# Order of VectorE's work at a map's end: the side item's evacuation ahead of the inverted sums

**Trace summary.** One profiled execution on the slowest core, in us unless ns is written; L12 is line 12 of the kernel. 1 busy time (PEld: TensorE's weight loads), 2 busy tenths in 40 slices (PEclk: granted clock), 3 DMA queues, 4 the chain that ended last, 5 costly groups with the idle time before them and its releaser, 6 DMA issues.

```text
span 2343.5 us, 64367 instructions; the slowest of 8 cores (2329.6 to 2343.5 us)
## 1 busy us (share of the span) xinstructions
PE 2019.1 (86%) x23499; PEld 831.9 (35%) x23728; DVE 918.8 (39%) x1852; ACT 2053.5 (88%) x2312; POOL 454.0 (19%) x515
## 2 busy tenths in 40 slices
PE   4759889998899998999978888989899889998847
PEld 2533333433334433334333333423343333433324
DVE  5732553334533345433322224323443333432344
ACT  4639889998899998989999999999999999999901
POOL 5853443114441133421100000000000000100000
PEclk9979999999999999999999999999999999999977
DMA  9551122021102111222461131112311113110110
GB/s 241 171 100 26 38 42 42 22 51 39 47 22 41 33 49 26 58 50 60 91 131 42 42 96 42 42 22 51 114 42 43 42 57 105 42 42 13 40 57 36
DMA packets 59000, 137.72 MB, mean 59 GB/s; under 512 B 12960, under 2 KB 33856, under 8 KB 52560
## 3 DMA queue, kind: packets, MB, share of 16 engines
q1 hardware_dynamic: 31136, 86.33, 14.8%
q0 software_dynamic: 27568, 47.27, 8.3%
HBM read 112.54 MB, written 33.59 MB: 62 GB/s over the span
## 4 chain that ended last, share of the span: by engine, by line
PE 56%; ACT 21%; DVE 9%; issue 8%; DMA 3%; POOL 2%; DVEq 0%; ACTq 0%; POOLq 0%; SPq 0%
ACT pt L1196 19%; PE psS L665 19%; PE psX L681 12%; PE psZ L698 7%; PE psP L607 5%; PE psP L599 4%; DVE zq L919 3%; PE psP L746 2%; DMA wv_s<-wv 2%; PE psP L711 2%; PE psP L734 1%; PE pn L746 1%; ACT zb L1175 1%; DVE zt L923 1%; DMA wk_s<-wk 1%
## 5 line engine op out<-in xcount | busy, mean ns | idle before, releaser
L1196 ACT ACTIVATE pt<-psS 128x1024 bf16<-128x1024 f32 x2048 | 1920.4, 1034 | 113.0 <-PE psS L665 107.5
L665 PE MATMUL psS<-Qb,Kb 64*64 64x512 bf16 x8192 | 847.8, 400 | 131.8 <-ACT pt L1196 102.8
L681 PE MATMUL psX<-pt,Vb 64*64 64x512 bf16 x4096 | 614.8, 387 | 0.3 <-ACT pt L1196 0.3
L681 PE MATMUL psY<-pt,Vb 64*64 64x512 bf16 x4096 | 608.0, 387 | 2.2 <-issue 2.2
L665 PEld LDWEIGHTS psS<-Qb,Kb 64*64 64x64 bf16 x8192 | 269.2, 104 | 845.0 <-issue 826.0
L698 PE MATMUL psZ<-pt,ones_s 128*32 128x512 bf16 x4096 | 318.4, 388 | 0.5 <-ACT pt L1196 0.5
L681 PEld LDWEIGHTS psX<-pt,Vb 64*64 64x64 bf16 x4096 | 249.3, 108 | 101.0 <-issue 21.0
L681 PEld LDWEIGHTS psY<-pt,Vb 64*64 64x64 bf16 x4096 | 227.1, 108 | 2.6 <-issue 2.6
L1281 POOL DMA_DIRECT2D attn_s<-anbuf x32 | 17.9, 559 | 784.2 <-DVE anbuf L955 717.5
L607 PE MATMUL psP<-hT,wk_s 128*128 128x512 bf16 x355 | 111.0, 411 | 39.5 <-DVE tes L835 22.3
L1237 POOL TENSOR_TENSOR Est<-tec,tos 128x512 bf16<-128x512 f32 x48 | 60.8, 1267 | 377.6 <-DVE toc L838 376.5
(11 more groups left out here) (171 smaller groups left out, 1677.5 us busy)
## 6 DMA issues: line engine op xcount, KB each, us to landing
Kb<-K_s SPq DMA_DIRECT2D x192, 128.0 KB, 4.2
Vb<-V_s SPq DMA_DIRECT2D x24, 1024.0 KB, 6.0
xb<-x SPq DMA_DIRECT2D x32, 512.0 KB, 5.8
V_s<-vst POOLq DMA_DIRECT2D x64, 128.0 KB, 2.4
x<-x SPq DMA_DIRECT2D x16, 512.0 KB, 9.1
out<-zb POOLq DMA_DIRECT2D x16, 512.0 KB, 5.0
K_s<-Est POOLq DMA_DIRECT2D x32, 128.0 KB, 2.2
K_s<-Ost POOLq DMA_DIRECT2D x32, 128.0 KB, 2.2
```

The costliest lines, as they stand in the source:

```text
L665: mm = te.matmul(psS[kh * 64:kh * 64 + 64, p * 1024 + hd * 512:p * 1024 + hd * 512 + 512], Kb[ks % 3][r:r + 64, k0:k0 + 64], Qb[u % 3][m][ ...
L681: mm = te.matmul(bank[hd * 64:hd * 64 + 64, :], Vb[vs % 2][r:r + 64, j * 128 + hd * 64:j * 128 + hd * 64 + 64], pt[r:r + 64, p0 + hd * 512 ...
L1196: sc.activation(pt[:, r * 1024:r * 1024 + 1024], psS[:, p * 1024:p * 1024 + 1024], AF.Exp, scale=SCALE).then_inc(s_se, 1)
```

**Starting point.**

| what | value |
|---|---|
| device time, median of 3 runs | 2382.32 us (2341.5 to 2519.37) |
| the profiled execution's own time | 2345.01 us |
| its span on the slowest core | 2343.5 us (cores 2329.6 to 2343.5) |
| ScalarE busy | 2053.5 us, 88% |
| of that the exponentials | 1920.4 us, 2048 of them |
| TensorE matmul busy | 2019.1 us, 86% |
| VectorE busy | 918.8 us, 39% |
| TensorE's share of the chain that ended last | 56% |
| ScalarE's, VectorE's share of it | 21%, 9% |

**Reference program.**

```python
q = rope((x @ Wq)...) * scaling; k = rope((x @ Wk)...); v = (x @ Wv)...
probs = softmax(einsum('bhqd,bhkd->bhqk', q, k))
w = probs[:, :, 0] - lam * probs[:, :, 1]
attn = einsum('bhqk,bhkd->bhqd', w, v)
attn = attn * rsqrt(mean(attn * attn, -1) + EPS) * subln_g * (1 - LAMBDA_INIT)
x = x + attn.transpose(...) @ Wo
x = x + gated_experts(layernorm(x))
```

**Patch.** Inversion and spread move from steps 3 and 35, ahead of the side item's evacuation at 7 and 39, to steps 8 and 40 behind it. The squares and their mean move from step 8 to 16, ScalarE's root from steps 18 and 21 to 22 and 25, and the unit's last product from 27 to 28.

```diff
-ROOT_STEPS = (18, 21)
+ROOT_STEPS = (22, 25)
...
                 take_values(2 * u)
-            if (ls == 3 and u >= 1) or (ls == 35 and u < NU):
-                invert()
-                spread(zq)
             label, lo, hi = part_of(u, ls)
             if label and hi == NCH:
                 take(label)
             slot, b = burst_of(u, ls)
             if b == 2 and tail_slot(u, slot)[0] is not None:
                 after(*tail_slot(u, slot))
+            if (ls == 8 and u >= 1) or (ls == 40 and u < NU):
+                invert()
+                spread(zq)
             if ls == 8 and u >= 1:
                 second_map(u - 1)
+            if ls == 16 and u >= 1:
                 turn_squares(u - 1)
                 mean_square()
             if ls == 40 and u < NU:
...
-            if ls == 27 and u >= 1:
+            if ls == 28 and u >= 1:
                 finish_unit(u - 1)
```

**After the run.** Change in run time: -3.5%.

The changed kernel takes 2262.69 us (median of 4) against 2341.5 and 2348.35 us of the kernel before; the ratio is 0.9648, interval 0.9614 to 0.9682. The forecast was 2283. (The ratio leaves out the two longer runs of before, 2382.32 and 2519.37 us, and one of the changed kernel, 2391.45 us, in which one die's cores had a lower clock.)

A forecast was written before the change was run, and what follows sets the result against it. ScalarE's exponentials set the pace, fed by TensorE through two score slots. From 2345 us profiled, 54 and 14 us of stall cost (68) less some 6 given back, net 62, gave 2283 us; range 2262 to 2318.

The forecast's parts named there:

- the evacuation waited for the inversion and its spread and nothing else: At the map end read, the rotation emptying psP starts 0.24 us behind the spread, so it waited for nothing else.
- the 3.71 us: Time of the inversion's four small copies on VectorE, in the one map end that the prediction read.
- The factor of 1.6: At the map end read, ScalarE misses scores for 4.06 us, 1.6 times TensorE's stall of 2.52 us.
- 33.7 us of stall behind the rotation over 14 ends: TensorE's waits for psP behind the rotation at map ends; at 1.6 each they cost ScalarE about 54 us.
- The 14 us for the turned tiles of the output stage: TensorE's stalls behind the turned tiles, 8.6 us over 4 ends; at 1.6 they cost ScalarE about 14 us.
- The 6 us given back by late roots: In a few late units ScalarE may stand 2 or 3 us each at the root, some 6 us in all.
- The strongest way to a slower kernel: Mean-square chain late at the root in most of 32 units, some 4 us each: near 2405 us; slower given 0.03.

**Why the prediction was right in kind and short by a quarter.**

The forecast took 62 us off and 80 came off; the measured 2262.69 us stands 0.69 us inside the low end of the stated range, which is luck.

The main cause of the 80 us: before the change, at 18 of the map ends VectorE emptied psP, the one bank of the side items, only behind the inversion of the sums, and there that inversion's four small copies took 3.3 to 4.1 us in 17 of the 18, where at the other ends they took 0.7 to 0.9. GpSimd squared the rotated keys or queries at the same time. TensorE stood 2.3 us at the bank, ran for a while at half clock, and ScalarE, which sets the pace, lost 3.9 us an end, 69.7 us in all on the slowest core (62.2 to 69.9 over the eight). The change puts the evacuation first; the copies then fall behind most of the squares (0.7 to 1.1 us) and nobody waits for them.

- That the evacuation waited for the inversion and its spread and nothing else: right. With the inversion and spread alone moved behind the evacuation the kernel took 2293.65 us instead of 2342.75, and nine of the 18 ends lost nothing. With GpSimd's squares cut to 16 of 512 columns and the old order kept, the copies took 0.7 to 0.9 us and the kernel 2277.07 us; the 18 ends' whole loss was gone. The forecast took the 3.71 us as the copies' price and did not ask why four copies of 16 columns cost as much as five full tiles. The stall needed both, the stretched copies and their place ahead of the evacuation, and either remedy serves.
- The factor of 1.6 from TensorE's stall to ScalarE's loss, read at one end: right for these stalls (69.7 / 41.7 = 1.67 over all ends), but not a proportion. With only the spread moved behind the evacuation the kernel took 2303.98 us; the stall was 0.82 us an end shorter and the loss 2.2 us, so that 26.9 us of stall cost 29.3. The loss is about the stall itself, and some 1.4 us more where the clock falls to half, which 17 of the 18 ends were now spared.
- The term that was mis-sized: 33.7 us of stall behind the rotation over 14 ends, at 1.6 put at 54 us. The waits were counted from 230 us on, which left out one rotation (15 with 36.1 us in the main loop), and three ends at which the waiting item is a projection of values (5.6 us) were not summed at all. 41.7 us at 1.6 are 67; measured were 69.7.
- The 14 us for the turned tiles of the output stage (8.6 us of stall at 1.6, of which 1.0 lies behind the main loop and stayed), less 6 us given back, net 8: the later maps gave 10.0, but by another way and partly by chance. Those tiles waited directly behind the squares. Moving squares and roots later, without the reordering, took that wait from 7.5 to 1.6 us and the kernel from 2342.75 to 2333.19; the reordering without it made the wait 10.0 us. And the same waits cost the eight cores of the run before between 7.9 and 14.7 us in these maps.
- The 6 us given back by late roots: wrong. In the main loop of the changed kernel no wait of ScalarE for the squares appears at all; it waits there for scores (30.3 us) and hardly for anything else. The steps left between squares and root were enough also where statistics stood in front: in all 31 units whose root lies in the main loop the mean was ready, by 0.8 us at the least.
- What the forecast did not say: the reordering alone gives only 49 of the 80 us. Inversion, product and squares are then one piece of 8.2 us in the end read, longer than the 7.5 us between two evacuations, and the nine maps that begin a unit among those 18 still lose 1.2 us on average (the one whose clock fell, 3.9). The later squares are a condition of the full gain, not a cost.
- The strongest way to a slower kernel, roots late in most of the units, did not occur.

**What to carry to other kernels.**

Where one engine both empties a bank that another waits for and runs a chain that nobody awaits soon, put the evacuation first, and see that the chain behind it is shorter than the time to the next evacuation, or cut it in two. Ask of any small instruction whose mean hides two lengths (here 0.17 us and up to 2.65 us) what runs beside it: removing that neighbour was worth 66 us, where the whole change was worth 80. When counting stalls, begin the window at the first of them and sum every item that can be the waiting one.

**What was not expected of the hardware.**

Copies of 32 x 16 elements between SBUF tiles on VectorE stretched to as much as 2.65 us each beside GpSimd's tensor operations, and in one end the addition of two tiles of 64 x 16 took 2.50 us instead of 0.18, while the copy out of PSUM beside GpSimd's addition kept its 0.69 us. The Trainium skill, page "SBUF — State Buffer", section "Who interferes with whom", says that VectorE's copies in a fast mode, and its operations with two SBUF inputs, share a port with GpSimd, and that the one which comes second is blocked for the other's whole instruction. The traces agree that the stretch comes from GpSimd's squares: before the change every copy of more than 0.3 us ended 0.03 to 0.04 us behind the second square or the sum of the two, and with short squares the stretch was gone, though GpSimd still issued its stores beside the copies. That these copies ran in a fast mode no row shows, nor that the later starter is the one that waits: at most of the ends the first stretched copy is recorded as starting ahead of the first square, by up to 0.56 us.

On the slowest core before the change a stall of 2.3 us on average was followed by half clock at all 18 ends (granted clock 0.95 over 34 us, 512-column matmuls of 0.63 in place of 0.38 us); with the spread moved, at 1.5 us on average, it was so at one of 18. With stalls as before in the kernel that moved squares and roots alone, two ends kept full clock and their maps took 32.5 and 32.6 us where the others took about 34. So a stall's price has a step in it of about 1.5 us, and cutting 0.8 us off the stall returned 2.2.

But the length of a stall does not decide alone whether the clock falls. It fell behind stalls of 1.70 us before the change and stayed full behind one of 2.09 us with the spread moved. On the other cores of the run before, whose stalls sum to the same 41.6 to 42.1 us, it fell at 13 to 18 of the 18 ends. The turned tiles show it best: with the old order, before the change and with small squares, TensorE waits for them 3.46 us in map 40 and 2.50 us in map 58 on every core, and the two maps together took from 4 to 16 us longer than after the change, at granted clocks from 1.00 down to 0.79. One core's price of a wait is therefore not the price on the next.
